# Layer with routed experts on eight cores: 128-slot tiles, weights kept between tiles, conversions issued one at a time

### Which function is being tuned?

```python
# x: (8, 2048, 2048) f32; 32 query heads of 64, 8 key/value heads; 8 experts of width 1408, 2 of them per token
q, k, v = xn @ Wq.T, xn @ Wk.T, xn @ Wv.T                 # xn = layernorm(x)
probs = softmax(einsum('bqhst', qh, kh) / 8)              # 4 query groups x 8 heads, no mask
a_dot = probs @ v
a_mem = elu(q) @ memory / (elu(q) @ memory_norm)
x = x + a_dot * (1 - w) + a_mem * w                       # w = sigmoid(memory_weight)

xn = layernorm(x)
p = softmax(xn @ router_w.T); topk_w, topk_idx = top_k(p, 2); topk_w /= sum(topk_w)
moe = sum over e of combine[:, e] * ((silu(xn @ gate_w[e]) * (xn @ up_w[e])) @ down_w[e])
shared = (silu(xn @ s_gate_w + b) * (xn @ s_up_w + b)) @ s_down_w + b   # width 2816
x = x + moe + shared
```

### What does the change do?

The expert weights are laid out as twelve pieces of equal size per expert (four of gate and four of up, 352 columns each, and four of down), each 128 rows of 5632 values. The 96 pieces are converted with one transfer outstanding: 58 during attention, one behind the first step of each group; 26 between the loads of the shared expert's weights; and the last expert's twelve inside the first twelve routed tiles. Routed tiles are now 39 of 128 slots. All twelve pieces of an expert have a buffer of their own; an index past the end, which moves nothing, stands for a piece whose expert is that of the tile before. TensorE holds the tokens and streams the weights (128x352), so the hidden rows come out by token and are transposed on TensorE for the down matmuls. In attention, the product with the values runs two steps behind the scores instead of one.

```diff
-TS = 256
-NJ = 23
-NSLOT = NJ * TS
-NSUB = NSLOT // P
-UNITS = NE * (IC + 4)
-GN = 9
+GC = 352
+NG = 4
+NPC = 2 * NG + 4
+PW = KC * GC
+EI = IC * P
+NJ = 39
+NSLOT = NJ * P
+UNITS = NE * NPC
+SKIP = float(1 << 20)
+LATE = (NE - 1) * NPC
...
+TN, TB = turn_tables()
+HCH = {"h0": (0, 2), "h1": (2, 5), "h2": (5, 8), "h3": (8, 11)}
...
-        def convert(lo, hi):
-
-            for u in range(lo, hi):
-                e, k = u // (IC + 4), u % (IC + 4)
-                if u >= 4:
-                    g.wait_ge(s_cv[u % 4], 16 * (u // 4))
-                if k < IC:
-                    o = (e * IC + k) * P
-                    g.dma_start(gu_b[o:o + P, :], gu_d[o:o + P, :]).then_inc(s_cv[u % 4], 16)
-                else:
-                    o = (e * 4 + k - IC) * P
-                    g.dma_start(dn_b[o:o + P, :], dn_d[o:o + P, :]).then_inc(s_cv[u % 4], 16)
+        def convert(u):
+
+            if u >= 1:
+                g.wait_ge(s_cv[(u - 1) % 2], 16 * ((u - 1) // 2 + 1))
+            g.dma_start(ew_b[P * u:P * (u + 1), :], ew_d[P * u:P * (u + 1), :]).then_inc(s_cv[u % 2], 16)
 
...
-        g.wait_ge(s_ln, 13)
-        convert(0, 84)
-
-        g.wait_ge(s_x2[2], 64)
-        load_sgu(0)
-        load_sgu(1)
-        done = 84
+        for u in range(58):
+            g.wait_ge(s_pv, NT * u + 1)
+            convert(u)
+            if u == 57:
+                g.wait_ge(s_x2[2], 64)
+                load_sgu(0)
+                load_sgu(1)
+        done = 58
         for c in range(2, SC):
             load_sgu(c)
-            convert(done, min(done + 2, UNITS))
-            done = min(done + 2, UNITS)
+            for _ in range(2 if c % 3 == 0 and c > 3 else 1):
+                convert(done)
+                done += 1
...
+        last_row = g.to_reg(UNITS * P - 1)
+
+        def load_piece(j, c):
+
+            if j >= 1:
+                if c < 2 * NG:
+                    g.wait_ge(s_du if c % 2 else s_dg, NG * (j - 1) + c // 2 + 1)
+                else:
+                    g.wait_ge(s_dd, 4 * (j - 1) + c - 2 * NG + 1)
             g.indirect_dma_start(
+                out=piece(c), out_offset=None, in_=ew_b if j >= NT else ew_b[0:P * LATE, :],
+                in_offset=bass.IndirectOffsetOnAxis(ap=gidx[:, NPC * j + c:NPC * j + c + 1], axis=0),
+                bounds_check=last_row, oob_is_err=False).then_inc(s_ew[c], 16)
 
         def gather_x(j):
             if j >= 2:
+                g.wait_ge(s_xt, TN[(j - 3, "x1")] + 1)
+            g.indirect_dma_start(
+                out=xg(j)[:, :], out_offset=None, in_=xn_r,
+                in_offset=bass.IndirectOffsetOnAxis(ap=tabs[:, 2 * j:2 * j + 1].bitcast(U32), axis=0)
+            ).then_inc(s_xg[j % 2], 16)
+
+        def add_rows(j):
+
+            g.wait_ge(s_ya, 2 * j + 2)
+            g.wait_ge(s_yd, 2 * j + 2)
+            if j >= 1:
+                g.wait_ge(s_acc, 16 * j)
             g.indirect_dma_start(
                 out=out_d, out_offset=bass.IndirectOffsetOnAxis(
+                    ap=tabs[:, 2 * j:2 * j + 1].bitcast(U32), axis=0),
+                in_=ysb[:, D * (j % 3):D * (j % 3 + 1)], in_offset=None, compute_op=ALU.add
             ).then_inc(s_acc, 16)
 
...
+        for c in range(4, NPC - 1):
+            load_piece(0, c)
         for i in range(4):
             g.wait_ge(s_ost[i], 16 * NT)
+        load_piece(0, NPC - 1)
         for j in range(NJ):
+            if j == 15:
+
+                for i in range(2):
+                    g.wait_ge(s_cv[i], 16 * (UNITS // 2))
+            for c in range(NPC):
+                if c == 6 and LATE + j < UNITS:
+
+                    convert(LATE + j)
+                if j + 1 < NJ:
+                    load_piece(j + 1, c)
+                if j >= 1 and c == 2:
+                    add_rows(j - 1)
+                if c == 4 and j + 2 < NJ:
                     gather_x(j + 2)
+        add_rows(NJ - 1)
...
                 scores(G, tc)
+                if it >= 2:
+                    weighted(it - 2)
...
-                if it >= 1:
-                    weighted(it - 1)
+        weighted(NB * NP * NT - 2)
         weighted(NB * NP * NT - 1)
...
+        def turn(j, k):
+
+            key = (j, k)
+            before = TB[key][1]
+            if before is not None:
+                t.wait_ge(s_xtev, before + 1)
+            ps = turn_bank(key)
+            if k[0] == "x":
+                if k == "x0":
+                    t.wait_ge(s_xg[(j + 1) % 2], 16 * ((j + 1) // 2 + 1))
+                for q in range(8):
+                    o = P * (8 * (k == "x1") + q)
+                    ins = t.transpose(ps[:, 64 * q:64 * (q + 1)].bitcast(BF16), xg(j + 1)[:, o:o + P], ident[:, :])
+            else:
+                lo, hi = HCH[k]
+                t.wait_ge(s_dh, NG * j + int(k[1]) + 1)
+                for q in range(lo, hi):
+                    ins = t.transpose(ps[:, 64 * (q - lo):64 * (q - lo + 1)].bitcast(BF16),
+                                      hrow[:, P * q:P * (q + 1)], ident[:, :])
             ins.then_inc(s_xt, 1)
 
         t.wait_ge(s_jev, JP["rank"] + 1)
+        turn(-1, "x0")
+        turn(-1, "x1")
         t.wait_ge(s_o, 4 * NT)
+        t.wait_ge(s_h, len(SEQ))
+
+        def gate_up(j, gg):
+            n = NG * j + gg
+            if gg == 0:
+                t.wait_ge(s_xtev, TN[(j - 1, "x1")] + 1)
+            for part in range(2):
+                t.wait_ge(s_ew[2 * gg + part], 16 * (j + 1))
+                if n >= 2:
+                    t.wait_ge(s_dsil if part == 0 else s_dh, n - 1)
+                o = 1024 * part + 512 * (n % 2)
+                w = piece(2 * gg + part)
+                for kc in range(KC):
+                    ins = t.matmul(psS[:, o:o + GC], xgT(j)[:, P * kc:P * (kc + 1)], w[:, GC * kc:GC * (kc + 1)],
+                                   start=(kc == 0), stop=(kc == KC - 1))
+                ins.then_inc(s_dg if part == 0 else s_du, 1)
+
+        def down(j, dc, lo, hi):
+            if lo == 0:
+                t.wait_ge(s_ew[2 * NG + dc], 16 * (j + 1))
+                if 4 * j + dc >= 2:
+                    t.wait_ge(s_yd if dc % 2 else s_ya, 2 * j + dc // 2)
+            w = piece(2 * NG + dc)
+            for c in range(lo, hi):
+                ins = t.matmul(psV[:, 512 * (dc % 2):512 * (dc % 2 + 1)], hT[:, P * c:P * (c + 1)],
+                               w[:, 512 * c:512 * (c + 1)], start=(c == 0), stop=(c == IC - 1))
+            if hi == IC:
+                ins.then_inc(s_dd, 1)
+
         for j in range(NJ):
+            gate_up(j, 0)
+            gate_up(j, 1)
+            turn(j, "h0")
             if j + 1 < NJ:
+                turn(j, "x0")
+            gate_up(j, 2)
+            turn(j, "h1")
+            if j + 1 < NJ:
+                turn(j, "x1")
+            gate_up(j, 3)
+            turn(j, "h2")
+            t.wait_ge(s_xtev, TN[(j, "h1")] + 1)
+            down(j, 0, 0, 5)
+            turn(j, "h3")
+            t.wait_ge(s_xtev, TN[(j, "h2")] + 1)
+            down(j, 0, 5, 8)
+            t.wait_ge(s_xtev, TN[(j, "h3")] + 1)
+            down(j, 0, 8, IC)
+            for dc in range(1, 4):
+                down(j, dc, 0, IC)
 
 
...
+        def routed_h(j, gg):
+            n = NG * j + gg
+            v.wait_ge(s_du, n + 1)
+            v.wait_ge(s_dsil, n + 1)
+            if gg == 0 and j >= 1:
+                v.wait_ge(s_xt, TN[(j - 1, "h3")] + 1)
+            own.mark(v.tensor_tensor(hrow[:, GC * gg:GC * (gg + 1)],
+                                     psS[:, 1024 + 512 * (n % 2):1024 + 512 * (n % 2) + GC],
+                                     sl[:, GC * (n % 2):GC * (n % 2 + 1)], ALU.mult), s_dh)
+
...
+        own.mark(v.memset(same[:, 0:1], 0.0))
+        own.mark(v.tensor_tensor(same[:, 1:NJ], texp[:, 1:NJ], texp[:, 0:NJ - 1], ALU.is_equal))
+        own.settle()
+        own.mark(v.tensor_scalar(texp[:, :], texp[:, :], float(NPC * P), None, ALU.mult))
+        own.settle()
+        own.mark(v.scalar_tensor_tensor(texp[:, :], same[:, :], SKIP, texp[:, :], ALU.mult, ALU.add))
+        own.settle()
+        own.mark(v.tensor_tensor(
+            gidx[:, :].rearrange("p (j c) -> p j c", c=NPC), texp[:, :].unsqueeze(2).to_broadcast([P, NJ, NPC]),
+            icon[:, :].unsqueeze(1).to_broadcast([P, NJ, NPC]), ALU.add), s_rt)
```

More of the change, by code:

```diff
@@ L95, with turn_tables @@
 JB, JP = job_tables()
+def turn_tables():
+    place, on_bank, last = {}, {}, {}
+    seq = [(-1, "x0"), (-1, "x1")]
+    for j in range(NJ):
+        seq += [(j, k) for k in ("h0", "x0", "h1", "x1", "h2", "h3") if k[0] == "h" or j + 1 < NJ]
+    for n, key in enumerate(seq):
+        bank = 0 if key[1] in ("h0", "h1", "h2") or key == (-1, "x0") else 1
+        place[key] = n
+        on_bank[key] = (bank, last.get(bank))
+        last[bank] = n
+    return place, on_bank
+TN, TB = turn_tables()
+HCH = {"h0": (0, 2), "h1": (2, 5), "h2": (5, 8), "h3": (8, 11)}
 SEQ = [(0, 0), (0, 1), (0, 2), (1, 0), (0, 3), (1, 1), (1, 2), (1, 3)] + [
```

(167 more changed lines are left out.)

81 lines of the change are left out of this document (16 added, 65 removed).

### Where does the old version spend its time?

One profiled execution on the slowest core, in us unless ns is written; L12 is line 12 of the kernel. 1 busy time (PEld: TensorE's weight loads), 2 busy tenths in 40 slices (PEclk: granted clock), 3 DMA queues, 4 the chain that ended last, 5 costly groups with the idle time before them and its releaser, 6 DMA issues.

```text
span 4686.2 us, 71608 instructions; the slowest of 8 cores (4645.9 to 4686.2 us)
## 1 busy us (share of the span) xinstructions
PE 3623.0 (77%) x27827; PEld 2142.1 (46%) x28138; DVE 941.6 (20%) x2192; ACT 1323.4 (28%) x1639; POOL 559.2 (12%) x647
## 2 busy tenths in 40 slices
PE   2751210566998998778899989999889998998997
PEld 1320000233444444443344434457667666766765
DVE  2210000122343433423010112221111111111111
ACT  1110000456998999981000000001001100100110
POOL 0000000000000000000300000022223222222321
PEclk9776655777999999998899999999999999999999
DMA  9499999999121120105989945569999999999997
GB/s 168 112 113 124 122 123 133 124 124 135 56 69 69 69 79 28 60 2 112 109 121 128 123 98 161 143 218 300 302 298 296 308 301 294 303 305 298 294 307 203
DMA packets 114149, 788.65 MB, mean 168 GB/s; under 512 B 15648, under 2 KB 16160, under 8 KB 48800
## 3 DMA queue, kind: packets, MB, share of 16 engines
q0 software_dynamic: 75952, 656.52, 65.7%
q1 hardware_dynamic: 37872, 127.54, 8.6%
HBM read 879.37 MB, written 237.58 MB: 238 GB/s over the span
## 4 chain that ended last, share of the span: by engine, by line
PE 58%; another core or an unknown queue 13%; DMA 12%; ACT 8%; issue 4%; DVE 4%; ACTq 0%; POOL 0%; DVEq 0%; SPq 0%; POOLq 0%
PE psS L813 16%; PE psS L736 12%; PE psV L828 10%; ACT pb L898 8%; DMA wqr<-wq_b 7%; PE psV L780 6%; PE psV L650 3%; PE psS L635 3%; PE psQ L696 2%; DMA xb<-x 2%; PE psV L622 1%; PE psS L599 1%; PE psS L590 1%; DMA x2s<-x_r 1%
## 5 line engine op out<-in xcount | busy, mean ns | idle before, releaser
L898 ACT ACTIVATE pb<-psS 128x1024 bf16<-128x1024 f32 x1024 | 1019.5, 1022 | 693.7 <-PE psS L635 666.6
L813 PE MATMUL psS<-xgT,guB 128*128 128x256 bf16 x8096 | 892.1, 273 | 8.2 <-DMA guB<-gu_b,gidx 4.0
L813 PEld LDWEIGHTS psS<-xgT,guB 128*128 128x128 bf16 x8096 | 792.8, 98 | 108.5 <-issue 9.8
L736 PE MATMUL psS<-xlnT,sgu_sb 128*128 128x512 bf16 x2757 | 617.3, 383 | 41.0 <-issue 15.8
L650 PE MATMUL psV<-va,pb 128*128 128x65 bf16 x8192 | 433.7, 195 | 106.7 <-ACT pb L898 82.5
L650 PEld LDWEIGHTS psV<-va,pb 128*128 128x128 bf16 x8192 | 344.6, 98 | 303.3 <-issue 270.5
L828 PE MATMUL psV<-dnr,hT 128*128 128x512 bf16 x1978 | 465.9, 398 | 6.9 <-issue 4.4
L736 PEld LDWEIGHTS psS<-xlnT,sgu_sb 128*128 128x128 bf16 x2816 | 276.5, 98 | 379.8 <-issue 55.4
L929 ACT ACTIVATE sl<-psS 128x256 bf16<-128x256 f32 x253 | 96.9, 383 | 1230.6 <-PE psS L813 1054.0
L696 PE MATMUL psQ<-xlnT,wqr 128*128 128x512 bf16 x610 | 243.7, 400 | 223.4 <-DMA wqr<-wq_b 213.2
L635 PE MATMUL psS<-qT,kT 64*128 64x512 bf16 x2048 | 409.7, 397 | 0.0
(11 more groups left out here) (133 smaller groups left out, 2035.1 us busy)
## 6 DMA issues: line engine op xcount, KB each, us to landing
gu_b<-gu POOLq DMA_DIRECT2D x88, 1024.0 KB, 39.4
dn_b<-dn POOLq DMA_DIRECT2D x32, 1408.0 KB, 45.3
xb<-x SPq DMA_DIRECT2D x32, 1024.0 KB, 14.9
wqr<-wq_b SPq DMA_DIRECT2D x64, 512.0 KB, 5.1
sgu_sb<-sgu POOLq DMA_DIRECT2D x22, 1024.0 KB, 16.4
x_r<-xb SPq DMA_DIRECT2D x16, 1024.0 KB, 7.5
x2s<-x_r SPq DMA_DIRECT2D x64, 256.0 KB, 3.2
out<-osb SPq DMA_DIRECT2D x64, 256.0 KB, 2.7
```

The lines of the kernel that those rows point to most:

```text
L736: ins = t.matmul(ps, sgu[:, o:o + P], xln((tb + 1) % 4, kc, 0, 512), start=(kc == 0), stop=(kc == KC - 1))
L813: ins = t.matmul(ps, gubuf(n)[:, D * part + P * kc:D * part + P * (kc + 1)], xgT(j)[:, TS * kc:TS * (kc + 1)], start=(kc == 0), stop=(kc = ...
L898: own.mark(s.activation(pb[:, 1024 * (it % 3):1024 * (it % 3 + 1)], psS[:, 1024 * (it % 2):1024 * (it % 2 + 1)], AF.Exp, scale=SCALE), s_ex)
```

### How fast was the old version?

| | us |
|---|---|
| time, median of 3 runs | 4699.25 (4696.83 to 4752.5) |
| time of the profiled execution | 4687.78 |
| its span on the slowest core (core 4) | 4686.2 |
| spans of the eight cores | 4645.9 to 4686.2 |
| TensorE busy (share of the span) | 3623.0 (77%) |
| ScalarE busy | 1323.4 (28%) |
| VectorE busy | 941.6 (20%) |
| GpSimd busy | 559.2 (12%) |

### Did it help?

Change in run time: -20.2%.

The kernel takes 3770.65 us, median of 10 runs (3749.55 to 4095.65), against 4708.77 us for the kernel before in the same series; the ratio is 0.7984, with a 95% interval of 0.7947 to 0.8022, faster by a fifth.

The account below looks back on a forecast made before the run. It took conversions starving TensorE of query weights to bound attention, and full DMA engines the routed stage; attention to 1560, shared expert to 2570 and 1440 routed gave 4010 us, less for looser order: 3985, range 3850 to 4140.

Parts of the forecast that it names:

- both causes: Attention: conversions fill the DMA engines and TensorE waits for query weights; routed experts: DMA engines full at 300 GB/s.
- a credit of 25 us: Attention: allowance for the looser order of scores and values, taking the kernel's end from near 4010 to 3985 us.
- attention ends near 1560 us: Attention: prologue ends near 385 us, then 1024 steps of 1.12 to 1.2 us; end 547 us earlier.
- 1.12 to 1.2 us: Attention loop: time claimed per exponential step, from the kernel before's 1.12 us without conversions, over 1024 steps.
- a little: Attention: gain if the looser order of scores and values helps, lowering the end from near 4010 to 3985 us.
- 33 us a routed tile: Routed stage: 19.3 us gate and up, 9.6 us down, about 4 us transposes and waits; times 39 is 1285.
- the 4 us for 27 transposes and their waits: Routed tile: about 4 us claimed for transposes and waits, within the 33 us a tile.
- 155 us of expert switches and start: Routed stage: 10 us at each of seven expert switches, 20 more at three, and 25 at the start.
- The shared expert was left as long as before, at 1009 us: Shared expert: 26 larger conversions for 36, about the same bytes, so still 1009 us, ending near 2570.
- The way to the other side: Routed stage: skipped pieces cost like fetched ones, 39 DMA-bound tiles, 2300 us, kernel about 4870; slower by over 2%: 0.02.

### Why was the prediction wrong?

The forecast was 3985 us (3850 to 4140) and the measured time is 3770.65 us: the direction, both causes and their places were right, but three terms of the sum were sized too dear, and together they put the time outside the range. Before a credit of 25 us the sum was 4010 us, and the slowest core took 3739.5: attention ended 98 us earlier than put, the shared expert took 11 us less, and the routed stage 160 less (109 on its tiles and 64 on its start and switches, less 13 for the way out of the last rows, which had no term).

**The main cause of the outcome was foreseen.** In the kernel before, 84 conversions issued early with four outstanding hold the DMA engines (0.96 busy from 300 to 1200 us), and TensorE starves for query weights. Its waits for them in these 900 us (us in total, times, longest):

```profile
PE psV L622 <- DMA wqr<-wq_b: 326.1, 14, 32.0
PE psQ L696 <- DMA wqr<-wq_b: 213.2, 10, 141.3
```

Pacing alone (each conversion tied to its place in attention, one outstanding), put into the kernel before, takes it from 4687.78 to 4132.1 us, 556 of the 947 us. Putting the early start with four outstanding into the kernel after costs 507 us (4248.27). Most of that is the number outstanding: with the early start but one conversion outstanding the kernel takes 3854.56 us, and a query-weight load lands in 10.1 us for 45.0 with four (3.6 when paced). The Trainium skill, "DMA: Bandwidth & Descriptors", section "Queues, rings and completion order", says that each DMA engine takes turns between the queues that have work, a packet at a time. The trace agrees: with four outstanding, from 300 to 650 us, GpSimd's queue moved 2004 packets and SyncE's 1972. The packets of the conversions are 18 KB and those of the loads under 4, so with turns one for one the loads had 10.2% of the engines' time and the conversions 89.5%. What the number outstanding changes is how often the conversions' queue has work: with one outstanding it held 67% of the engines' time, and SyncE's queue moved 4876 packets for its 1744.

**Step that missed: attention ends near 1560 us.** It ended at 1461.5. The start was put at 385 us and came at 365. The rest is the step: 1.12 to 1.2 us was taken from the kernel before, whose product with the values runs one step behind the scores, and running it two steps behind was given only "a little", 25 us in the end. It is worth about 80 us: with one step behind put back, attention lasts 1176.6 us (1.15 a step) instead of 1096.2 (1.07), and the kernel 3819.55 us. So the miss is that 1.12 us was taken for the pace of the loop, where it was the pace of its old order. The conversions themselves lengthened the steps by less: the kernel before with pacing alone has 1185 us of attention, 1.16 a step against 1.12 in the stretch of the kernel before that has none.

**Step that missed: 33 us a routed tile.** It is 30.2 us. The matmul terms were right (9.55 us for 64 matmuls of 352 columns is 19.1 a tile, and 9.6 of down). The term that was too dear is the 4 us for 27 transposes and their waits. The only row behind it was the old kernel's 8.7 us for 32 transposes in a block; there TensorE idles between them, as in these rows:

```profile
4242.59 0.22 PE L795 MATMUL psQ<-ident,xg 128*128 128x128 bf16 x1 [1.12 <-issue]
4247.26 1.01 PE L795 MATMUL psQ<-ident,xg 128*128 128x128 bf16 x8 [0.92 <-DVE xgT L1263]
```

Spread between matmul groups the 27 take about 1.5 us and no wait. Over 39 tiles the 2.8 us are 109 us.

**Step that missed: 155 us of expert switches and start.** They cost 91 us (13 at the start, 31 and 28 at the two switches that fall among the late conversions, 18 for the other five together). I put 10 us on every switch and 20 more on three; a switch that has none beside it costs 1.4 to 6.0 us in this kernel (6.0 to 9.6 on the slowest core of the one with no conversion in the routed stage). My reading, which no run tests by itself, is that an expert's 17.3 MB arrive over the two tiles in which its buffers are freed and used: at the 345 GB/s that the trace has at one such switch they are 50 us, by my estimate, against 60 of two tiles, where the sum had 58 us at 300 GB/s.

**What held.** The shared expert was left as long as before, at 1009 us; from the last exponential to the first silu of the routed stage it is 1000.1 us before and 997.6 after, so leaving it unchanged was right, and most of the 11 us come from where the stages were cut. Kept weights are what carries the small tiles: with every tile fetching its pieces again the kernel takes 4948.69 us, DMA share 1.00 at 303 GB/s. The way to the other side, skipped pieces as dear as fetched ones, did not come: in two tiles without a switch the DMA share is 0.28 and 0.32. The routed stage brings 299 us, from fewer slots and less time per slot: 39 x 128 = 4992 slots at 30.2 us a tile for 23 x 256 = 5888 at some 68. No run changes the tile size or the roles in the matmuls (TensorE holding the tokens and streaming the weights) alone, so how much each brings is not shown.

**The late conversions.** With the last expert's twelve conversions in the first twelve routed tiles, the two switches of expert among them cost 31 and 28 us; with the twelve moved among the shared expert's loads they cost 7.3 and 7.6. Yet the kernel took 3781.09 us then, for 3741.01: the routed stage gains only 28 us, since the five later switches cost 41 us on its slowest core, where they cost 18 in the kernel after, and the stretch before it loses 83, since one queue carries both the conversions (16.0 us from issue to landing there) and the weight loads behind them. Why the later switches became dearer is open.

Added up on the slowest core: pacing about 556, the second step of slack about 80, the routed stage 299, which is 935 of the 947 us. The parts were measured from different kernels, each on one or two executions, and executions of one kernel differ by up to some 30 us, so the remaining 12 are not assigned.

### What carries over to other kernels?

Background copies share the DMA engines with the loads that TensorE needs next, and here the number outstanding (394 us) mattered more than when they start (114 us): keep one outstanding, tie its pace to the foreground loop, and check the landing time of a foreground load beside the work it feeds. If weights are kept between tiles, smaller tiles save padding at no traffic; if they are not, smaller tiles raise the traffic (39 fetches of an expert's weights for 23 here). A pace or a wait read from the old kernel carries the old order of instructions in it: when the change alters that order, cost the step anew from the engine that bounds it.

### What did the runs show of the hardware?

- Exponentials of 128x1024 that find their input ready overlap: in the kernel after sixteen take 15.10 us, 0.94 each, though each lasts 1.04 on average. With the values one step behind the scores seven take 7.17 us: there every second one overlaps the one before it (the first two take 1.94 us, though each lasts 1.02) and the next starts about 0.11 us after its end. In all, 771 of the 1023 successors overlap in the kernel after and 417 with one step of slack. The Trainium skill, "ScalarE: Activation LUTs", section "What ACT_TABLE_LOAD costs", puts the overlap of activations back to back at about 93 ns; both traces are near it, (16 x 1.041 - 15.10) / 15 = 0.10 us and 2 x 1.02 - 1.94 = 0.10 us.
- One conversion of 1.44 MB takes 16.0 us from issue to landing beside the shared expert's loads (with 38 there), and with one outstanding at the early start 22 were issued in 350 us, 15.9 us each; with four outstanding it was 26, 13.5 us each. I had estimated 11.5 from 125 GB/s, which counts the bytes of the other loads too; the conversions' own queue moved 36.14 MB in those 350 us, 103 GB/s. A group of attention takes 17.1 us, so the pacing fits with little to spare.
- A load of query weights competed by packets, not by bytes: with four conversions outstanding both queues moved some 2000 packets in 350 us, and a 512 KB load landed in 45.0 us; with one outstanding, where the conversions left the engines a third of their time, it landed in 10.1.
- Pieces that are skipped still leave packets. The kernel after and the one that fetches everything have the same 130719 packets, but the first has 64624 of them under 512 B and the second 17008; the difference, 47616, is 31 tiles that skip x 12 pieces x 128 rows.
- The granted clock followed the work: from 400 to 500 us it was 0.59 (1.2 GHz for most of the time) with the early start and four outstanding, where TensorE was busy 23 of the 100 us, and 1.00 (2.4 GHz) in the kernel after, where it was busy 96.
